# Two 3x3 convolutions computed by minimal filtering along x instead of directly, in an eight-core kernel of four fused blocks

## What was changed

Along x, each row is cut into 16 tiles of two outputs from four inputs. Four combinations of the inputs (frequencies 0 to 3: d0-d2, d1+d2, d2-d1, d1-d3, each 32 rows x 16 tiles = 512 columns) are multiplied by four combinations of the three taps of a weight row (g0, g0+g1+g2, g0-g1+g2, g2; the halving of the middle two is done on the output). Each frequency needs 3 rows of taps x 3 products, so a convolution is 36 matmuls of 512 columns (those of frequency 0 are made as twice as many of 256). GpSimd makes the mixed weights, and the low parts of the second convolution's weights; ScalarE and VectorE make the other parts of the weights while the attention is normalised. The image is now written plain to `plane`; VectorE, GpSimd and ScalarE make the combinations and their high and low parts, and VectorE puts the outputs together again from the four banks. The constants of the second block are made earlier, those of the batch norms (`norms`) later, and six matmuls that nobody reads (`warm`) are issued ahead of the first convolution. The depthwise taps now take high parts first, then low parts, for the upper half. Cut to its core:

```diff
+        x1p_flat = x1p[:].rearrange("p j a b -> p (j a b)")
+        tiles_in = [b.rearrange("p (j a b) -> p j a b", j=2, b=W // 2)
+                    for b in (x1p_flat[:, 0:SLOT], x1p_flat[:, SLOT:2 * SLOT], tiles_low[:, 0:SLOT], tiles_low[:, SLOT:2 * SLOT])]
...
+        plane = S4
...
+        sums = work[:, HALF:HALF + 4 * HALF].rearrange("p (f n) -> p f n", f=4)
+        mixes = [E[:, n, :] for n in range(4)]
+        wsum = G[:, TAPS * T * 128 - HALF:TAPS * T * 128 - HALF + 3 * C]
+        wmix = [[b[:].rearrange("p a b -> p (a b)")[:, n * 3 * C:(n + 1) * 3 * C] for n in range(2)] for b in (x2, E)]
...
+        def weights_of(cw, part, f):
+            return cw[:, part, 3 * C * f:3 * C * (f + 1)]
+        def column_of_taps(n, dx):
+            return cstage[n].rearrange("p (y x o) -> p y x o", y=3, x=3)[:, :, dx, :]
+        def raw_weights(n, f):
+            if f in (0, 3):
+                return column_of_taps(n, 0 if f == 0 else 2)
+            return wmix[n][f - 1].rearrange("p (y o) -> p y o", y=3)
...
+        def tile_columns(n, rows):
+            return plane[:, rows, n:n + W - 1:2]
+        def differences(f, rows):
+            a, b, op = ((0, 2, ALU.subtract), (1, 2, ALU.add), (2, 1, ALU.subtract), (1, 3, ALU.subtract))[f]
+            return tile_columns(a, rows), tile_columns(b, rows), op
+        def tiles_of(slot, part, rows):
+            return tiles_in[slot][:, part, rows, :]
+        def sums_of(f, rows):
+            return image(sums[:, f, :], W // 2)[:, slice(rows.start - 1, rows.stop - 1), :]
...
+        INNER_ROWS = slice(1, H + 1)
+        FREQS = (0, 3, 1, 2)
+        SLOT2 = (3, 1, 2, 0)
...
+            def mixed_weights(n):
+                y = lambda ap: ap.rearrange("p (y o) -> p y o", y=3)
+                if n:
+                    pool.wait_ge(S["tp"], 3)
+                g.tensor_tensor(y(wsum), column_of_taps(n, 0), column_of_taps(n, 2), ALU.add).then_inc(S["tp"], 1)
+                pool.wait_ge(S["tp"], 3 * n + 1)
+                g.tensor_tensor(y(wmix[n][0]), y(wsum), column_of_taps(n, 1), ALU.add).then_inc(S["tp"], 1)
+                g.tensor_tensor(y(wmix[n][1]), y(wsum), column_of_taps(n, 1), ALU.subtract).then_inc(S["tp"], 1)
...
+            pool.wait_ge(S["c_in"], 32)
+            mixed_weights(0)
+            mixed_weights(1)
+            for n, f in enumerate(FREQS):
+                pool.wait_ge(S["wh"], 6 + n)
+                g.tensor_tensor(split_weights(c2, 1, f), raw_weights(1, f), split_weights(c2, 0, f).bitcast(F32), ALU.subtract)\
+                    .then_inc(S["tp"], 1)
+            pool.wait_ge(S["img"], 1)
+            pool_sums(0, inner_rows(0))
+            pool.wait_ge(S["tp"], 11)
+            pool.wait_ge(S["th"], 1)
+            pool_low(0, 0, inner_rows(0))
+            pool.wait_ge(S["img"], 2)
+            pool_sums(1, INNER_ROWS)
+            pool.wait_ge(S["tm"], 6)
+            pool_sums(3, INNER_ROWS)
+            pool.wait_ge(S["tp"], 14)
+            pool.wait_ge(S["th"], 4)
+            pool_low(SLOT2[3], 3, INNER_ROWS)
+            pool.wait_ge(S["tm"], 8)
+            pool_sums(1, INNER_ROWS)
...
+            def warm(b, n):
+                for _ in range(n):
+                    mm(bank(b), wkvq[:, 0, 0:128], half_of(xs[:, 0, :], 0), start=True, stop=True)
+            def products(out, cw, f, slot, part, wparts, first, rows, start=False, stop=False):
+                n, last = 0, len(rows) * len(wparts) - 1
+                for dy in rows:
+                    for i in wparts:
+                        m = mm(out, weights_of(cw, i, f)[:, dy * C:(dy + 1) * C], tiles_of(slot, part, slice(dy + first[0], dy + first[1])),
+                               start=start and n == 0, stop=stop and n == last)
+                        n += 1
+                return m
+            def whole(b, cw, f, slot, high, n_high, low, n_low, done):
+                pe.wait_ge(S[high], n_high)
+                products(bank(b), cw, f, slot, 0, (0, 1), (0, H), (0, 1, 2), start=True)
+                pe.wait_ge(S[low], n_low)
+                products(bank(b), cw, f, slot, 1, (0,), (0, H), (0, 1, 2), stop=True).then_inc(S[done], 1)
+            for i in range(3):
+                m = mm(bank(4)[0:96, i:i + 1], w("pwS")[:, i * 96:(i + 1) * 96], w("dwb")[:, i:i + 1], start=True, stop=True)
+            m.then_inc(S["bias_ps"], 1)
+            warm(1, 6)
             pe.wait_ge(S["zeroed"], 4)
-            pe.wait_ge(S["wh"], 3)
-            pe.wait_ge(S["wl"], 2)
-            conv(c1, (4, 5), "ah", "al", "c1_ps")
-            pe.wait_ge(S["wt_in"], 16)
-            for i in range(3):
-                m = mm(bank(0)[0:96, i:i + 1], w("pwS")[:, i * 96:(i + 1) * 96], w("dwb")[:, i:i + 1], start=True, stop=True)
-            m.then_inc(S["bias_ps"], 1)
-            pe.wait_ge(S["w1"], 1)
-            mm(bank(0)[:, 128:256], ones[:], w1d[:], start=True, stop=True).then_inc(S["bias_ps"], 1)
-            pe.wait_ge(S["wl"], 3)
-            conv(c2, (6, 7), "hh", "hl", "c2_ps")
-            pe.wait_ge(S["zeroed"], 6)
+            pe.wait_ge(S["wh"], 5)
+            pe.wait_ge(S["wl"], 5)
+            upper, lower = (0, HR), (HR, H)
+            out0, out1 = bank(0)[:, 0:256], bank(5)[:, 256:512]
+            pe.wait_ge(S["th"], 1)
+            products(out0, c1, 0, 0, 0, (0, 1), upper, (0, 1), start=True)
+            pe.wait_ge(S["th"], 2)
+            products(out0, c1, 0, 0, 0, (0, 1), upper, (2,))
+            products(out1, c1, 0, 0, 0, (0, 1), lower, (0, 1, 2), start=True)
+            pe.wait_ge(S["tp"], 12)
+            pe.wait_ge(S["tl"], 1)
+            products(out0, c1, 0, 0, 1, (0,), upper, (0, 1, 2), stop=True)
+            products(out1, c1, 0, 0, 1, (0,), lower, (0, 1, 2), stop=True).then_inc(S["c1_ps"], 1)
+            whole(1, c1, 1, 1, "th", 3, "tl", 2, "c1_ps")
+            whole(2, c1, 2, 2, "ta", 1, "tl", 3, "c1_ps")
+            whole(3, c1, 3, 3, "ta", 2, "tl", 4, "c1_ps")
+            pe.wait_ge(S["wh"], 9)
+            pe.wait_ge(S["tp"], 10)
+            whole(7, c2, 3, SLOT2[3], "th", 4, "tp", 15, "c2_ps")
+            whole(5, c2, 1, SLOT2[1], "th", 5, "tl", 5, "c2_ps")
+            whole(6, c2, 2, SLOT2[2], "ta", 3, "tl", 6, "c2_ps")
+            pe.wait_ge(S["ta"], 4)
+            pe.wait_ge(S["tl"], 7)
+            for last, part in ((bank(4)[:, 0:256], upper), (bank(3)[:, 256:512], lower)):
+                products(last, c2, 0, SLOT2[0], 0, (0, 1), part, (0, 1, 2), start=True)
+                products(last, c2, 0, SLOT2[0], 1, (0,), part, (0, 1, 2), stop=True).then_inc(S["c2_ps"], 1)
+            pe.wait_ge(S["zeroed"], 11)
...
+            def spatial(h, n, part):
+                i = DORDER[n]
+                for dx in range(3):
+                    c0 = PADD + (dx - 1) * DIL[i]
+                    m = mm(bank(3 * h + n)[0:96, :], wf[:, i, dx].rearrange("p y r -> p (y r)"),
+                           x1p[:, part, image_rows(h), c0:c0 + W], start=dx == 0 and part == 0, stop=dx == 2 and part == 1)
+                return m
+            pe.wait_ge(S["x1h"], 2)
+            for n in range(3):
+                spatial(0, n, 0)
+            pe.wait_ge(S["x1l"], 1)
+            for n in range(3):
+                spatial(0, n, 1).then_inc(S["tap_ps"], 1)
+            pe.wait_ge(S["x1h"], 4)
+            pe.wait_ge(S["x1l"], 2)
+            for n in range(3):
+                spatial(1, n, 0)
+                spatial(1, n, 1).then_inc(S["tap_ps"], 1)
...
-            a_(c1[:, 0, :], cstage[0], ACT.Copy).then_inc(S["wh"], 1)
+            for n, cw in enumerate((c1, c2)):
+                for f in FREQS:
+                    if f in (1, 2):
+                        act.wait_ge(S["tp"], 3 * n + f + 1)
+                    a_(split_weights(cw, 0, f), raw_weights(n, f), ACT.Copy).then_inc(S["wh"], 1)
+            a_(identr[:], w("ident"), ACT.Copy).then_inc(S["wh"], 1)
...
+            act.wait_ge(S["zeroed"], 3)
+            for h in range(2):
+                act.wait_ge(S["mul"], h + 1)
+                a_(plane[:, inner_rows(h), 1:W + 1], image(half_of(raw, h), W), ACT.Identity, bias=vec("rb")).then_inc(S["img"], 1)
+            def act_high(slot, f):
+                a_(tiles_of(slot, 0, INNER_ROWS), sums_of(f, INNER_ROWS), ACT.Copy).then_inc(S["ta"], 1)
...
+            act.wait_ge(S["tm"], 2)
+            act_high(2, 2)
+            act.wait_ge(S["tm"], 3)
+            act_high(3, 3)
+            act.wait_ge(S["c1_ps"], 2)
+            a_(mixes[0], bank(1), ACT.Identity, scale=0.5, bias=vec("c1b")).then_inc(S["img"], 1)
+            act.wait_ge(S["tm"], 9)
+            act_high(SLOT2[2], 2)
+            act.wait_ge(S["tm"], 10)
+            act_high(SLOT2[0], 0)
+            act.wait_ge(S["c2_ps"], 2)
+            act.wait_ge(S["bnv"], 1)
+            a_(mixes[1], bank(5), ACT.Identity, scale=0.5, bias=c2b1[:, 0:1]).then_inc(S["img"], 1)
+            act.wait_ge(S["zeroed"], 5)
+            for h in range(2):
```

(165 more changed lines are left out.)

101 lines of the change are left out of this document (33 added, 68 removed).

## What the kernel has to compute

```python
def _L0_conv_ref(x, qw, qb, kw, kb, vw, vb, rw, rb, c1w, c1b, c2w, c2b):
    ...
    wv = (vsum[:, :, None] + qkv) * denom[:, None, :]
    wv = wv.reshape(Bz, -1, Hd, Wd)
    attn = jnp.einsum('oc,bchw->bohw', rw, wv) + rb[None, :, None, None]
    h = conv_general_dilated(attn, c1w, (1, 1), 'SAME', ...) + c1b[None, :, None, None]
    h = conv_general_dilated(h, c2w, (1, 1), 'SAME', ...) + c2b[None, :, None, None]
    return h * x + x
...
x = _L0_conv_ref(x, ...)   # then L1 (dilated depthwise convolutions, softmax attention over the pixels),
x = _L1_conv_ref(x, ...)   # L2 (norm, pooling, scans along rows and columns, upsampling),
x = _L2_conv_ref(x, ...)   # L3 (1x1, deformable 3x3, 1x1 convolution); each reads the x of the one before
x = _L3_conv_ref(x, ...)
```

## The kernel as it stood

| | us |
|---|---|
| time, median of 3 runs | 213.02 (212.78 to 222.6) |
| the profiled execution: its own time | 212.23 |
| its span, slowest core (all cores 208.1 to 210.4) | 210.4 |
| TensorE matmul busy | 183.0 (87%), 770 instructions |
| VectorE busy | 116.8 (56%) |
| ScalarE busy | 91.1 (43%) |
| GpSimd busy | 56.3 (27%) |
| mean granted TensorE clock of the cores | 0.971 to 0.992 of full speed |

### One profiled run, no edit

The page is one execution under the profiler, slowest core; times in us unless marked ns, Lnnn a source line. Parts: engine busy times, 40 slices in busy tenths (PEclk is TensorE's granted clock), DMA queues, the critical chain, the costliest instruction groups (busy, mean ns, idle before and its releaser), DMA issues. The chain is left out here.

```text
span 210.4 us, 2275 instructions; the slowest of 8 cores (208.1 to 210.4 us)
## 1 busy us (share of the span) xinstructions
PE 182.3 (87%) x770; PEld 116.0 (55%) x770; DVE 116.8 (56%) x258; ACT 91.1 (43%) x181; POOL 56.2 (27%) x69
## 2 busy tenths in 40 slices
PE   0199968999999998899969958989799899998992
PEld 0199656777776435335746734578445454444541
DVE  0366479203216979610475678267397987479431
ACT  2256432002117562874332115358865566355503
POOL 8600030004000000000260007003467888733220
PEclk9999996999999999999996999999999999999999
DMA  5867000000000000000000000030011011100101
GB/s 143 271 204 224 3 0 2 0 0 3 2 0 0 0 0 0 0 3 0 0 0 0 3 0 0 0 112 26 25 42 37 25 48 39 48 19 0 50 0 51
DMA packets 3388, 7.27 MB, mean 35 GB/s; under 512 B 560, under 2 KB 2224, under 8 KB 3120
## 3 DMA queue, kind: packets, MB, share of 16 engines
q1 hardware_dynamic: 2176, 3.41, 5.4%
q10 hardware_dynamic: 432, 2.14, 3.2%
q0 software_dynamic: 768, 1.57, 2.3%
HBM read 6.00 MB, written 1.11 MB: 34 GB/s over the span
## 5 line engine op out<-in xcount | busy, mean ns | idle before, releaser
L473 PE MATMUL psum<-attn,c 128*128 128x512 f32 x108 | 28.3, 425 | 2.8 <-ACT c L891 2.7
L368 POOL DMA_INDIRECT G<-quad_table,ix x24 | 24.0, 998 | 23.9 <-PE psum L721 15.1
L520 PE MATMUL psum<-xs,identr 128*128 128x512 f32 x89 | 27.6, 423 | 0.0
L473 PEld LDWEIGHTS psum<-attn,c 128*128 128x128 f32 x108 | 21.5, 201 | 9.1 <-issue 3.1
L1439 DVE TENSOR_TENSOR G<-psum,G 128x1024 f32<-128x1024 f32 x12 | 14.6, 1216 | 9.3 <-ACT G L1027 7.2
L520 PEld LDWEIGHTS psum<-xs,identr 128*128 128x128 f32 x89 | 16.3, 189 | 5.8 <-issue 3.2
L334 POOL TENSOR_TENSOR work<-x 128x256 f32<-128x256 f32 x2 | 1.5, 726 | 55.7 <-DVE x L1253 55.7
L1023 ACT ACTIVATE G<-psum,wt 128x512 f32<-128x512 f32 x16 | 10.9, 684 | 9.4 <-PE psum L705 6.4
L401 PE MATMUL psum<-wkvq,xs 128*128 128x256 f32 x24 | 5.5, 421 | 9.9 <-DVE xs L1096 9.9
L727 PE MATMUL psum<-G,E 128*128 128x512 f32 x24 | 12.7, 612 | 0.0
L748 PE MATMUL psum<-G,work 128*128 128x512 f32 x24 | 12.2, 592 | 0.0
(11 more groups left out here) (276 smaller groups left out, 339.1 us busy)
## 6 DMA issues: line engine op xcount, KB each, us to landing
G<-in_spread SPq DMA_DIRECT2D x1, 1152.0 KB, 6.0
wt<-in_rest ACTq DMA_DIRECT2D x1, 1127.0 KB, 12.5
G<-in_convs SPq DMA_DIRECT2D x1, 576.0 KB, 12.1
G<-in_convs ACTq DMA_DIRECT2D x1, 576.0 KB, 13.4
quad_table<-work SPq DMA_DIRECT2D x1, 576.0 KB, 3.4
xin<-in_x SPq DMA_DIRECT2D x1, 512.0 KB, 7.1
out_x<-res SPq DMA_DIRECT2D x4, 128.0 KB, 1.9
wa<-in_first ACTq DMA_DIRECT2D x1, 385.0 KB, 7.3
```

Of the source, the lines that this page charges most:

```text
L368: pool.indirect_dma_start(gathers[:, h, k, t, :], None, table, bass.IndirectOffsetOnAxis(ap=ix[:, at:at + 1], axis=0)).then_inc(gathered[K ...
L473: m = mm(bank(banks[h]), cw[:, i, tap * C:(tap + 1) * C], attn[:, j, dy + HR * h:dy + HR * h + HR, dx:dx + W], start=n == 0, stop=n == 26)
L520: mm(bank(b), identr[:], half_of(xs[:, 0, :], 0), start=True, stop=True)
```

## A guess before measuring

The prediction took TensorE to bound the convolutions: 213.0 us, less 10.3 gained there, plus 1.1 given back (0.4 gap before the taps, 0.7 later evictions), gives 203.8 us, range 201.0 to 207.5.

## On the chip

Faster: a run takes 2.7% less time than it did.

| | us |
|---|---|
| time before, median | 213.02 |
| time after, median of 5 runs | 206.58 (205.61 to 208.48) |
| ratio after to before, with its 95% interval | 0.9734 (0.9683 to 0.9784) |
| the profiled execution: its own time | 208.48 |
| its span, slowest core (all cores 201.6 to 206.7) | 206.7 |

The changed kernel is 2.7% faster by the ratio, and the medians lie 6.4 us apart. Of the five runs of the kernel before, two were slow ones (222.5 and 222.6 us), which the ratio leaves out; the other three took 212.78 to 213.02 us. The profiled execution of the changed kernel is the highest of its five.

A forecast was written before the change was run, and what follows sets the result against it.

The forecast's parts named there:

- TensorE bounds the convolutions, 36 matmuls of 0.248 us each: Both convolutions: 36 fewer matmuls in all, 8.9 us saved; they end near 52 us instead of 62.4, tiles mostly in time.
- 1.5 us for a low clock in convolution 1: Convolution 1: the low clock before and in it will still cost about 1.5 us.
- Convolution 1 starts 0.7 us earlier than before.: Start of convolution 1: about 32.5 us instead of 33.2, after normalisation ending at 31.3, an image copy and a combination.
- The 2.7 us wait for weights ahead of convolution 1 goes.: Ahead of convolution 1: TensorE's 2.7 us wait disappears because that convolution's weights are split earlier.
- 0.4 us from the last product to the first tap.: Between convolution 2 and the taps: a gap of about 0.4 us, given back from the gain.
- The taps keep their 9.1 us: Taps after the convolutions: no term of their own; what follows was taken as unchanged and moving forward.
- 0.7 us for a later end of the taps' evictions.: End of the taps: upper-half sums finish together and batch norm constants stand between VectorE's copies, about 0.7 us given back.

## Afterwards

### Why the prediction was right in its range and wrong in its steps

The forecast was 203.8 us, range 201.0 to 207.5; 206.6 was measured, near the upper end. It forecast a gain of 9.2 us, and 6.4 came. The main cause of the gain is that TensorE issues 36 instead of 54 matmuls per convolution: the two convolutions took 19.4 instead of 29.2 us from first to last matmul on the median core. Direct convolutions cut to 36 matmuls each (those of low image parts with high weights left out), with no filtering at all, took 19.0 us, and made a kernel with direct convolutions, whose weights were already split earlier, 8.3 us faster (208.5 to 200.2). The main cause of the shortfall is one GpSimd copy of 2304 columns that now runs between the last product and the first tap: it reads SBUF while VectorE has a product with two SBUF inputs on the critical path. With this copy moved behind that path the time was 204.2 us, 2.4 of the 2.8 us that were missing. With four of GpSimd's weight subtractions taken away too it was 203.7, but the intervals of these two times overlap. That 203.7 equals the forecast is partly luck, as the steps below missed in both directions.

- **TensorE bounds the convolutions, 36 matmuls of 0.248 us each** (forecast: 32.5 to 52 us, 19.5 us long). The mechanism is right and the length too, 19.4 us, but its makeup was luck. The forecast had 1.5 us for a low clock in convolution 1 and nothing for waits. Measured were 0 to 0.9 us for the clock, as on the cores at the low clock the six unread matmuls ahead had used up most of it, and 0.6 to 1.5 us of waits for tiles, the most on cores at the full clock.
- **Convolution 1 starts 0.7 us earlier than before.** Wrong: it started 1.0 us later on the median core (33.5 against 32.5) and 2.8 us later on the slowest; in the profile of the kernel with the copy moved, which is the same up to there, it was 32.9 on the median core. The forecast took the weights' split as free because it came earlier, and gave it no term in the normalisation. By size it is small (1.35 us per 1152 columns before), but beside GpSimd's subtractions VectorE's two pairs of 384 columns each took 2.64 and 1.89 us; without them each pair took 1.01, and convolution 1 started at 32.0 us. On cores at the low clock the six unread matmuls came on top (2.91 us instead of 1.65); taking them out moved the start 1.5 us but not the time.
- **The 2.7 us wait for weights ahead of convolution 1 goes.** That idle stretch went, but it was worth more than its length, and the forecast did not ask what it is worth without filtering. The kernel before, with only the weights' low part made earlier and TensorE's wait for the second convolution's weights moved, took 208.5 us, 4.1 us less. Its convolution 1 started 2.4 us earlier, and both convolutions took 27.7 instead of 29.2 us, since matmuls right behind the pause had run at the low clock too. Over this small change filtering as built brings 2.0 us (the two intervals just touch): 8.3 less in the convolutions, 3.4 more ahead of them, 2.1 behind them, 0.7 in the taps.
- **0.4 us from the last product to the first tap.** Wrong: 1.95 us (and before, the first tap came without any wait, so the loss is 2.1 us). The GpSimd copy started in that moment, and one product of 256 columns on VectorE took 1.81 instead of 0.42 us. With the copy later the wait was 0.56 us, near the forecast.
- **The taps keep their 9.1 us** (the forecast had no term for them). Not so on four of eight cores: 10.5 us at a mean clock of 0.83, right behind the 1.95 us wait. With the copy moved none of eight did so.
- **0.7 us for a later end of the taps' evictions.** Not there: from the end of the taps to the end of the product behind them it was 5.3 us before and after.

The missed terms are 1.7 us at the start (1.1 by that second profile), 1.7 at the wait ahead of the taps and 0.7 in the taps' clock; the evictions give back 0.7. The sum, 3.4 us, is a little more than the 2.8 us that the forecast was too low, as medians over cores and the slowest core don't agree in full, and as the start differs by some 0.6 us from one execution to the next.

### What to carry to other kernels

Before work is given to an idle GpSimd, list what VectorE does at that time with both inputs in SBUF: each such operation can wait for the end of a GpSimd one that reads SBUF (0.42 became 1.81 us), and long GpSimd copies that nobody needs soon belong behind the critical path. Try what is cheap about a large change by itself: here two waits and one moved subtraction made the kernel before 4.1 us faster, where the whole change made it 6.4 us faster. A wait of TensorE in a chain of matmuls can cost more than its length (2.4 us of pause went with 1.45 us of slower matmuls). The releaser named in its row tells which condition came last, and the rows just before it tell what would have come last without it: here a cast that nobody needed yet came last, and a needed subtraction only 0.5 us ahead of it.

### What the runs showed of the hardware

Waits of TensorE of 1.95 and 2.7 us were followed by a lower granted clock, the shorter one on some cores of an execution and not on others. Behind 2.7 us of idle time ahead of convolution 1 all eight cores had 0.76 or 0.88 from 26 to 40 us; without it six had 1.00. A wait of 1.95 us ahead of the taps was followed by 0.83 or 0.84 from 53 to 63 us on four of eight cores in the changed kernel, on five of eight without four of GpSimd's subtractions, and on one of eight without the six unread matmuls, 10 of 24 in all. With a wait of 0.56 us there (the two runs with the copy moved) it was none of 16.

This is a part of why the slowest core is slow: in the changed kernel's profiled execution the core with the full clock throughout took 201.6 us and the slowest 206.7. Between these two cores 1.3 us lie in the unread matmuls and 1.4 in the taps, and 1.0 us was there before the spread of the denominators began.

The memset of 2048 columns on GpSimd, which only writes, held up no operation of VectorE (a product with both inputs in SBUF took 0.42 us beside it), while a copy of 2304 columns held one up for 1.4 us.
